# Token rows that carry the normalised value as two fp16 halves, transposed as 16-bit tiles, and eight output buffers

**Trace summary.** One profiled execution on the slowest core, in us unless ns is written; L12 is line 12 of the kernel. 1 busy time (PEld: TensorE's weight loads), 2 busy tenths in 40 slices (PEclk: granted clock), 3 DMA queues, 4 the chain that ended last, 5 costly groups with the idle time before them and its releaser, 6 DMA issues.

```text
span 862.2 us, 23424 instructions
## 1 busy us (share of the span) xinstructions
PE 704.5 (82%) x7545; PEld 492.9 (57%) x7545; DVE 618.0 (72%) x3004; ACT 431.1 (50%) x1571; POOL 307.4 (36%) x481
## 2 busy tenths in 40 slices
PE   0895898888887878888888888878873799999994
PEld 0774665544444444444545444567762587888883
DVE  5334777777777777777777777468775488888884
ACT  1113555444444444545455545145342488888882
POOL 4800112223232222222121212227877254555553
PEclk9997655555555555555555555789885899999998
DMA  4993111111111010111111110535522333333330
GB/s 129 163 230 120 32 33 44 34 42 41 33 34 39 30 43 31 43 30 43 32 42 39 34 42 18 152 105 173 167 88 99 94 98 101 100 106 104 103 95 1
DMA packets 75407, 64.38 MB, mean 75 GB/s; under 512 B 8346, under 2 KB 72193, under 8 KB 75313
## 3 DMA queue, kind: packets, MB, share of 16 engines
q1 hardware_dynamic: 67713, 50.31, 22.6%
q0 software_dynamic: 5984, 12.74, 4.0%
q10 hardware_dynamic: 1642, 0.49, 0.3%
HBM read 37.94 MB, written 27.32 MB: 76 GB/s over the span
## 4 chain that ended last, share of the span: by engine, by line
PE 42%; DVE 24%; ACT 16%; issue 8%; POOL 5%; DMA 4%; SPq 0%; DVEq 0%; POOLq 0%; ACTq 0%
PE pb L803 11%; DVE pb L1443 8%; ACT tanh_c L1116 5%; DVE h L1445 5%; ACT GC L1112 4%; POOL xs_d L669 4%; ACT S L1114 3%; PE pb L1013 3%; PE pb L840 3%; DMA Xp<-xs_d 2%; PE pb L998 2%; PE pb L866 2%; PE pb L1015 2%; PE pb L1014 2%; PE pb L1009 2%
## 5 line engine op out<-in xcount | busy, mean ns | idle before, releaser
L803 PEld LDWEIGHTS pb<-h,vp 128*128 128x128 bf16 x3840 | 142.5, 106 | 190.7 <-DVE h L1445 188.0
L803 PE MATMUL pb<-h,vp 128*128 128x32 f16 x3840 | 171.4, 190 | 54.8 <-DVE h L1445 41.6
L681 POOL DMA_INDIRECT out<-outb,out_i x91 | 89.0, 978 | 92.6 <-DVE outb L1628 85.1
L772 PE MATMUL pb<-xbuf,us 128*128 128x256 f32 x198 | 117.6, 699 | 0.0
L1112 ACT ACTIVATE GC<-pb 128x32 f32<-128x32 f32 x256 | 51.3, 200 | 130.0 <-PE pb L803 130.0
L1443 DVE TENSOR_TENSOR_SCAN pb<-S,GC 128x64 f32<-128x64 f32 x256 | 77.2, 302 | 32.6 <-ACT S L1114 18.6
L1116 ACT ACTIVATE tanh_c<-pb 128x32 f32<-128x32 f32 x256 | 50.4, 197 | 95.8 <-DVE pb L1443 95.8
L1445 DVE SCALAR_TENSOR_TENSOR h<-S,tanh_c 128x32 f16<-128x32 f32 x256 | 49.3, 192 | 67.2 <-ACT tanh_c L1116 67.2
L1219 ACT ACTIVATE Gl<-pb,pw 128x512 f32<-128x512 f32 x91 | 62.5, 687 | 25.0 <-PE pb L1000 25.0
L669 POOL DMA_INDIRECT xs_d<-stg,slot x64 | 62.6, 978 | 28.6 <-issue 17.5
L634 POOL TENSOR_TENSOR dinv<-degs,mhalf 128x2 f32<-128x2 f32 x32 | 22.2, 694 | 138.2 <-DVE degs L1391 138.2
(11 more groups left out here) (324 smaller groups left out, 1629.9 us busy)
## 6 DMA issues: line engine op xcount, KB each, us to landing
Xp<-xs_d SPq DMA_DIRECT2D x91, 130.0 KB, 2.1
adjn<-in_adj SPq DMA_DIRECT2D x32, 256.0 KB, 2.7
x_d<-x2s SPq DMA_DIRECT2D x33, 128.0 KB, 1.8
y_d<-ys SPq DMA_DIRECT2D x33, 128.0 KB, 1.8
X<-in_x SPq DMA_DIRECT2D x4, 912.0 KB, 18.5
xs_d<-zrow SPq DMA_DIRECT2D x1, 3640.0 KB, 13.8
yr<-y_d SPq DMA_DIRECT2D x8, 256.0 KB, 3.0
x2r<-x_d SPq DMA_DIRECT2D x8, 256.0 KB, 3.7
```

The source lines that it names most:

```text
L681: pool.indirect_dma_start(out_rows, bass.IndirectOffsetOnAxis(out_i[t % 4][:, 0:1], 0), outb[t % 4][:], None, bounds_check=B * T - 1, oob_ ...
L772: mm(o, us[:, q, :], xbuf[:], start=False, stop=False, skip_group_check=True)
L803: return mm(o, vp[p][:, q, :], h[:], start=False, stop=True, skip_group_check=True)
```

**Starting point.**

| what | value |
|---|---|
| median of 3 runs | 864.21 us (864.07 to 867.7) |
| the profiled execution | 864.02 us, span 862.2 us |
| busy over the span | PE 704.5 us, DVE 618.0, ACT 431.1, POOL 307.4 |
| 575 to 600 us (routing), busy of 25 us | PE 21.95, DVE 19.52, ACT 11.91, POOL 17.02; clock 0.89 |
| 625 to 650 us (routing), busy of 25 us | PE 18.68, DVE 19.46, ACT 12.75, POOL 19.07; clock 0.77 |
| 650 to 680 us (end of routing), busy of 30 us | PE 14.89, DVE 11.43, ACT 4.94, POOL 16.66; clock 0.62 |
| 760 to 800 us (pages), busy of 40 us | PE 39.47, DVE 34.02, ACT 33.35, POOL 21.08; clock 1.00 |
| L1219 gelu of 128x512 on ACT, x91 | 687 ns each |
| chain of waits, 638.92 to 670.64 us | ends in 24 sends of rows on POOL, L669, one every 1.27 us |

**Task.**

```python
# x: (32, 256, 128) after three earlier stages (a small graph stage, an LSTM of 256 steps, a graph stage)
def _L1_ffn_ref(x, gamma, beta, Wr, br, W1, b1, W2, b2):
    E, K = 8, 2
    mu = jnp.mean(x, axis=-1, keepdims=True)
    var = jnp.mean(jnp.square(x - mu), axis=-1, keepdims=True)
    xn = (x - mu) * jax.lax.rsqrt(var + EPS) * gamma + beta
    logits = jnp.einsum('bsd,de->bse', xn, Wr) + br
    top_vals, top_idx = jax.lax.top_k(logits, K)
    w = jax.nn.softmax(top_vals, axis=-1)
    ...
    for e in range(E):
        h = jax.nn.gelu(jnp.einsum('bsd,dh->bsh', xn, W1[e]) + b1[e], approximate=False)
        y_e = jnp.einsum('bsh,hd->bsd', h, W2[e]) + b2[e]
        y = y + y_e * w_full[..., e, None]
```

**Patch.** The normalised rows go, still in fp32, to a tile of their own (`xh`), which the transposes for the router read. From it ScalarE writes the fp16 upper half and VectorE the fp16 remainder into the 128 fp32 places of the row (256 fp16 values), once per block of 8 tiles. In the page stage TensorE makes two fp16 transposes of a page in place of one in fp32, and one VectorE copy of 127x256 fp16 values takes the place of ScalarE's copy and VectorE's subtraction. The output buffers and their indices go from four to eight. Some semaphores of the setup are merged.

```diff
+NOUT = 8
...
+        xh = ring("xh", 2, [P, NT, P])
...
-        outb, out_i = ring("outb", 4, [P, D]), ring("out_i", 4, [P, 1], U32)
+        outb, out_i = ring("outb", NOUT, [P, D]), ring("out_i", NOUT, [P, 1], U32)
...
+        def hi_of(tile):
+            return tile[:, :, P:P + P // 2].bitcast(F16)
+
+        def lo_of(tile):
+            return tile[:, :, P + P // 2:2 * P].bitcast(F16)
...
                 if half == 0:
                     pool.wait_ge(slot_ready, F + 1)
-                    pool.wait_ge(xh_ready, 2 * F + 1)
-                    if F == 0:
-                        pool.wait_ge(xh_first, 1)
...
-                    m = tr(XT[u][:, i * P:(i + 1) * P], stg[F % NBUF][:, 4 * u + i, P:2 * P], ident)
+                    m = tr(XT[u][:, i * P:(i + 1) * P], xh[F % 2][:, 4 * u + i, :], ident)
...
             def page_transpose(t):
                 pe.wait_ge(page_loaded[t % XR], 16 * (t // XR + 1))
-                tr(PT[t % 2], Xp[t % XR][:, P:2 * P], ident).then_inc(xt_ps, 1)
+                parts = Xp[t % XR][:, P:2 * P].bitcast(F16)
+                for i in range(2):
+                    m = tr(PT[t % 2][:, i * P:(i + 1) * P], parts[:, i * P:(i + 1) * P], identh[:])
+                m.then_inc(xt_ps, 1)
...
# ScalarE
-                    a = av(tile[:, i, P:2 * P], tile[:, i, 0:P], ACT.Identity, scale=rs_m[k][:, i:i + 1], bias=nb_m[k][:, i:i + 1])
+                    a = av(xh[k][:, i, :], tile[:, i, 0:P], ACT.Identity, scale=rs_m[k][:, i:i + 1], bias=nb_m[k][:, i:i + 1])
...
+            def upper(F):
+
+                act.wait_ge(xh_ready, 2 * F + 1)
+                if F == 0:
+                    act.wait_ge(xh_first, 1)
+                av(hi_of(stg[F % NBUF]), xh[F % 2][:], ACT.Copy).then_inc(hi_ready, 1)
...
                     normed_evacuate(2 * F + 2)
                     normed_evacuate(2 * F + 3)
+                    upper(F + 1)
                     if F + 3 < NF:
                         aggregate_evacuate(2 * F + 6)
                         aggregate_evacuate(2 * F + 7)
-
-            def page_evacuate(t):
-                act.wait_ge(xt_ps, t + 1)
-                if t >= 3:
-                    act.wait_ge(l1_ps, t - 2)
-                av(xT[t % 3][0:P - 1, 0:P], PB[6 + t % 2][0:P - 1, 0:P], ACT.Copy).then_inc(xT_ready, 1)
...
             for t in range(PAGES):
                 gelu(t)
                 gelu_upper(t)
-                if t + 2 < PAGES:
-                    page_evacuate(t + 2)
...
# VectorE
+            def lower(F):
+
+                dve.wait_ge(hi_ready, F + 1)
+                v.tensor_tensor(lo_of(stg[F % NBUF]), xh[F % 2][:], hi_of(stg[F % NBUF]), ALU.subtract)
...
             for F in range(NF):
+                if F:
+                    lower(F)
                 route(F)
+                if F == 0:
+                    lower(F)
                 assign(F)
...
-            def page_lower(t):
-                dve.wait_ge(xT_ready, t + 1)
-                v.tensor_tensor(xT[t % 3][0:P - 1, P:2 * P], PB[6 + t % 2][0:P - 1, 0:P], xT[t % 3][0:P - 1, 0:P], ALU.subtract).then_inc(xl_ready, 1)
+            def page_evacuate(t):
+                dve.wait_ge(xt_ps, t + 1)
+                if t >= 3:
+                    dve.wait_ge(l1_ps, t - 2)
+                v.tensor_copy(xT[t % 3][0:P - 1, :], PB[6 + t % 2][0:P - 1, 0:P].bitcast(F16)).then_inc(xl_ready, 1)
...
-                if t >= 4:
-                    dve.wait_ge(out_stored[t % 4], 16 * (t // 4))
+                if t >= NOUT:
+                    dve.wait_ge(out_stored[t % NOUT], 16 * (t // NOUT))
```

More of the change, by code:

```diff
@@ L148, in build @@
         ones3 = sb("ones3", [3, 2 * P], BF16)
-        onesh, trih = sb("onesh", [P, P], F16), sb("trih", [P, P], F16)
+        onesh, trih, identh = sb("onesh", [P, P], F16), sb("trih", [P, P], F16), sb("identh", [P, P], F16)
         betas = sb("betas", [P, P])
@@ L287, in build @@
          R_ready, dbc_sb, gwT_sb, bd_ready, z_ps, z_ready, h_ps, h_act, h_dve, s_ps, s_ready, sp_ps, sp_ready, z2_ps,
-         z2_ready, exp_in, exp_out, gate_ready, relu_ready, fused_ready, f_ps, x1_ready, pool_chain,
-         setup_ready, state_ready, var_a, rstd_a, dgs_ready, dgr_ready, rstd_first, var_first, tiny_ready) = (sem(n) for n in (
+         z2_ready, exp_in, gate_ready, relu_ready, fused_ready, f_ps, x1_ready, pool_chain,
+         setup_ready, state_ready, var_ready, rstd_ready, dgs_ready, roots_exps, tiny_ready) = (sem(n) for n in (
             "ln_nodes_ready", "ln_nodes_stored", "XA_loaded", "A1_ready", "Apk_ready", "Dg_ready", "adjT25_ps", "dbc_ps",
             "gwT_ps", "bp_ps", "R_ready", "dbc_sb", "gwT_sb", "bd_ready", "z_ps", "z_ready", "h_ps", "h_act", "h_dve",
-            "s_ps", "s_ready", "sp_ps", "sp_ready", "z2_ps", "z2_ready", "exp_in", "exp_out", "gate_ready", "relu_ready",
+            "s_ps", "s_ready", "sp_ps", "sp_ready", "z2_ps", "z2_ready", "exp_in", "gate_ready", "relu_ready",
             "fused_ready", "f_ps", "x1_ready", "pool_chain", "setup_ready",
-            "state_ready", "var_a", "rstd_a", "dgs_ready", "dgr_ready", "rstd_first", "var_first", "tiny_ready"))
+            "state_ready", "var_ready", "rstd_ready", "dgs_ready", "roots_exps", "tiny_ready"))
         (io_ps, g_ps, gates_ready, cell_ready, tanh_ready, h1_ready, h32_ready, h2_ready, hc_ready,
@@ L307, in build @@
          logits_ps, brg_ps, brg_ready, dif_ready, th_ready, oneh_ready, rank_ps, rank_read, count_ps, slot_ready, wrg_ready,
-         beta_ready, fold_ps, folded_w, biased, prep_ready, squares_ready, folded_ready, mx_ps, mx_ready, powers_ready, tri_ready,
+         beta_ready, fold_ps, folded_w, biased, squares_ready, folded_ready, mx_ps, mx_ready, powers_ready, tri_ready,
          whi_ready, wlo_ready, biases_ready, diag_ready_t, table_ps, table_ready,
-         xt_ps, xT_ready, xl_ready, l1_ps, gelu_ready, ghi_ready, glo_ready, l2_ps, out_ready) = (sem(n) for n in (
+         xt_ps, hi_ready, xl_ready, l1_ps, gelu_ready, ghi_ready, glo_ready, l2_ps, out_ready) = (sem(n) for n in (
             "ht_ps", "hts_ready", "c_ps", "x3_ready", "m_aggr", "rs_ready", "nb_ready", "xh_ready", "xhT_ps", "xnT_ready",
             "logits_ps", "brg_ps", "brg_ready", "dif_ready", "th_ready", "oneh_ready", "rank_ps", "rank_read",
-            "count_ps", "slot_ready", "wrg_ready", "beta_ready", "fold_ps", "folded_w", "biased", "prep_ready", "squares_ready", "folded_ready",
+            "count_ps", "slot_ready", "wrg_ready", "beta_ready", "fold_ps", "folded_w", "biased", "squares_ready", "folded_ready",
             "mx_ps", "mx_ready", "powers_ready", "tri_ready", "whi_ready", "wlo_ready", "biases_ready", "diag_ready_t", "table_ps", "table_ready",
-            "xt_ps", "xT_ready", "xl_ready", "l1_ps", "gelu_ready", "ghi_ready", "glo_ready", "l2_ps", "out_ready"))
+            "xt_ps", "hi_ready", "xl_ready", "l1_ps", "gelu_ready", "ghi_ready", "glo_ready", "l2_ps", "out_ready"))
         rows_sent = [sem(f"rows_sent{i}") for i in range(NBUF)]
@@ L319, in build @@
         x2_loaded = [sem(f"x2_loaded{i}") for i in range(NLD)]
-        out_stored = [sem(f"out_stored{i}") for i in range(4)]
+        out_stored = [sem(f"out_stored{i}") for i in range(NOUT)]
         tok = lambda a: a.rearrange("b (i s) d -> s b i d", s=TT)
@@ L377, in _ @@
                 sp.dma_start(w2st[:, :, c, :], io["L1_ffn_W2"][:, c * P:(c + 1) * P, :].rearrange("e h d -> h e d")).then_inc(ld_w, 16)
-            sp.wait_ge(prep_ready, 1)
+            sp.wait_ge(setup_ready, 2)
             sp.dma_start(b1s[:], io["L1_ffn_b1"].rearrange("e (c h) -> (e c) h", c=2)).then_inc(ld_bias, 16)
@@ L445, in _ @@
                 sp.dma_start(Xp[t % XR][:], xs_d[bass.ds(rows[t % ROWS], P), :]).then_inc(page_loaded[t % XR], 16)
-            for i in range(4):
-                sp.wait_ge(out_stored[i], 16 * len(range(i, PAGES, 4)))
+            for i in range(NOUT):
+                sp.wait_ge(out_stored[i], 16 * len(range(i, PAGES, NOUT)))
         @block.gpsimd
@@ L465, in _ @@
             pool.wait_ge(tiny_ready, 3)
-            pool.wait_ge(var_a, 1)
+            pool.wait_ge(var_ready, 1)
             link(tp.tensor_tensor(rs_a[:], mv_a[:, :, 1], bc(eps2[:, 0:1], [P, NTILE]), ALU.add))
-            tp.tensor_tensor(rs_a[:], rs_a[:], bc(mhalf[:, 0:1], [P, NTILE]), ALU.pow).then_inc(rstd_a, 1)
+            tp.tensor_tensor(rs_a[:], rs_a[:], bc(mhalf[:, 0:1], [P, NTILE]), ALU.pow).then_inc(rstd_ready, 1)
             tp.memset(S[:], 0.0).then_inc(gates_ready, 1)
@@ L510, in _ @@
             tp.memset(folded[:], 0.0)
-            tp.tensor_copy(onesh[:], ones).then_inc(prep_ready, 1)
+            tp.tensor_copy(onesh[:], ones).then_inc(setup_ready, 1)
             pool.wait_ge(gwT_sb, 1)
@@ L520, in _ @@
             for G in range(2):
-                pool.wait_ge(var_first, G + 1)
+                pool.wait_ge(var_ready, G + 2)
                 link(pw(ve_x[:], mv_x[:, :, 1], eps2[:], ALU.add))
```

(48 more changed lines are left out.)

**Effect.** The kernel needs nearly the same time, 0.47% more.

| | before | changed |
|---|---|---|
| median of 21 runs | 865.56 us (862.14 to 868.08) | 869.37 us (866.58 to 872.04) |
| changed / before | | 1.0047, 95% interval 1.0034 to 1.0059 |
| profiled execution, span | 864.02, 862.2 us | 869.31, 867.4 us |
| first send of rows starts | 578.60 us | 579.68 us |
| first send to the end of the last | 93.0 us | 97.6 us |

The kernel became 0.47% slower. It was forecast at 862.5 us (855 to 869). The stage rows tell where: of the 5.2 us between the two profiled spans, 1.1 us lie before the first send of rows, 4.6 us between the first and the last, and the page stage, which should have paid for it, is 0.4 us shorter.

A forecast was written before the change was run, and what follows sets the result against it. The prediction took TensorE to be full in the pages, with VectorE nearly level, and TensorE to wait for VectorE's routing. Pages -6 us and routing +5 us gave about 863 us; it predicted 862.5 us, range 855 to 869.

The forecast's parts named there:

- the size of the loss in routing: Routing: VectorE's added subtraction, about 1.2 us per block, shows in about four of eight blocks and costs 4 to 6 us.
- The path given for it: Routing: the subtraction, behind ScalarE's upper-half copy, stands before the routing that TensorE waits for, 13.8 us over eight blocks.
- the last 24 sends: Routing: the last three blocks are held by GpSimd's 24 sends, 1.27 us apart, which hide the subtraction.
- The copy on ScalarE: Routing: ScalarE's upper-half copy, estimated at 1.3 us, precedes VectorE's subtraction.
- 0.10 us saved per page on TensorE: Pages: two fp16 transposes take about 0.11 us where the fp32 one holds TensorE 0.21, saving 0.10 us per page.
- The term of 5 to 7 us: Pages: after the loop through both engines gives some back, 0.05 to 0.08 us gained for each of 91 pages.
- the forecast's own sum: Whole kernel: page gain and routing loss nearly cancel, -6 + 5 us, giving about 863 us.
- VectorE's copy: Pages: the copy of 127x256 replacing VectorE's 0.28 us subtraction of 127x128 was estimated at 0.40 us.
- bad case: Subtraction exposed in all blocks up to the sixth at 1.5 us or more, longer copy cancels transpose gain: 870 us.
- good case: Pages: a copy no longer than the subtraction lets TensorE keep 0.10 us, 9 us in all, ending near 858 us.
- TensorE is full in the pages: Pages: TensorE is busy 39.47 of 40 us at full clock, about 1.88 us per page.
- The dropped copy on ScalarE: Pages: removing ScalarE's copy gains nothing because it is not on the path; no size given.

**Why the prediction was wrong.**

**The main cause.** The change put a VectorE subtraction of 128x1024 (1.22 us, both operands in SBUF) into each of the eight blocks of routing, and this made routing 4.6 us longer (93.0 to 97.6 us; a second trace of either routing gave 94.2 and 98.1), while the page stage, which the change was to shorten, stayed at 168 us (168.6 to 168.2). With the subtraction left out, the kernel took 1.0015 of before in place of 1.0047.

**It costs on two paths at once.** Two loops of routing are about equally long. In one, VectorE's choice of experts releases TensorE's ranks, projection and scores of the next block; the subtraction stood in front of it. The other is GpSimd's row of sends and powers (of the variance, for the normalisation), 11.8 us a block without a pause; a send that began within the first 0.3 us of the subtraction took 1.77 to 2.00 us instead of 0.96 and ended 0.83 us after the subtraction did, while a send already under way was not lengthened. Reading the subtraction's second operand from PSUM took the hold off GpSimd, and GpSimd then waited up to 2.9 us for VectorE's slots: 1.0048. Moving the subtraction behind the choice of experts freed that path, and GpSimd, still held up, became the limit at 12.74 us a block: 1.0053. Only both together returned the time, 1.001, with the same 1.21 us of VectorE work per block (the second operand then held other data). The Trainium skill, "SBUF — State Buffer", section "Who interferes with whom" (The single rule), says that a VectorE instruction with two SBUF inputs contends with a GpSimd instruction that reads SBUF; the traces agree for sends and for powers.

**Right, in part by luck: the size of the loss in routing.** It was put at 4 to 6 us, and 4.6 was measured (3.4 to 5.1 with the second traces); the subtraction was put at 1.2 us and took 1.22. The path given for it, VectorE in front of what TensorE waits for, is one of the two; GpSimd's was not in the forecast, so the size came out right without half of its mechanism. That the last 24 sends would hide the subtraction was nearly right: up to the first of them the changed kernel had lost 3.7 us, and they took 32.9 us in place of 31.9, almost all of it one send of 1.77 us, since GpSimd is itself slowed there. The copy on ScalarE took 1.05 us (estimated 1.3) and cost nothing that shows: the kernel without the subtraction still had it, and its routing took the 94.2 us that routing without the copy took at nearly the same clock.

**The step that failed: 0.10 us saved per page on TensorE.** The forecast took 0.21 us, from the start of the fp32 transpose to the start of the bias matmul, for what the transpose costs, and put 0.11 for two fp16 ones. But that step holds some 0.10 us which stay. Done twice, the fp32 transposes start 0.11 to 0.12 us apart, and with one fp16 transpose in place of two the step fell from 0.21 to 0.15 or 0.16 us. One fp32 tile costs 0.11 to 0.12, two fp16 tiles twice 0.05 to 0.06: at most 0.01 us was saved, and the step was 0.21 us again after the change (0.217 and 0.208 averaged over the pages). The term of 5 to 7 us measured 0.4, which is less than two executions of the same page code differ by. Without it the forecast's own sum gives 4 to 6 us slower, and 3.8 us between the two medians came.

**A second error, without effect: VectorE's copy.** It was estimated at 0.40 us for 127x256 fp16 values and took 0.28, no more than the subtraction of 127x128 before it. The forecast had said that a copy no longer than the subtraction would leave TensorE the whole 0.10 us and end near 858 us; there was no gain to leave. So the 869.4 us near its bad case, 870 us, is no credit to that case: it had the longer copy give the transposes' gain back.

**Two sums that do not come out.** From the 864.2 us before, the good case (9 us gained, 5 lost) gives 860 us and not 858. The bad case, 1.5 us in each of six blocks and no gain, gives at least 873 and not 870. And the range, to 869 us, had no room for the case in which only the pages' gain stays out: 864.2 + 5 is 869.2.

**"TensorE is full in the pages" was too strong.** With a second fp32 transpose, 0.12 us more per page on TensorE, a page grew by 0.048 us (1.880 to 1.928); the rest came out of steps that had air, that in front of layer 1 above all (0.116 to 0.081 us on average). With one fp16 transpose fewer, 0.05 to 0.06 us less, the page stage fell by 0.04 to 0.06 us a page, so that here nearly all of it may have come back. In the kernel before, layer 1 of most second pages waited and began 0.06 to 0.09 us after VectorE's last operation of the page. The program's order offers a reason for the smaller growth: from layer 1 of one page through layer 2, the combine, the gelu's lower half and VectorE's copy to layer 1 two pages on there is one transpose, so a loop of two pages sees it once. No run isolated it, and it stays open. The dropped copy on ScalarE, 0.26 us a page, became idle time in front of the gelus (25.0 to 56.2 us) and was not on the path, as forecast. The eight output buffers and the merged semaphores of the setup were not tried alone.

**The rest.** The first send of rows started 1.1 us later. Of this, 0.6 us had arisen before GpSimd's first power of routing (561.53 to 562.15 us), but the same code of the kernel before gave 562.05 us there in another execution. From that power to the first send it was 17.1 us without the subtraction, in three traces, and 17.5 us with it. The kernel whose subtraction stands behind the choice of experts and reads PSUM, 1.001 of before, can't be told from the kernel before.

**What to carry to other kernels.**

The cost of an instruction on a pipelined engine is the step between two of its kind, not the step to whatever comes next, which can hold a gap that stays; look for a place in the same trace where several stand in a row. Before adding a VectorE operation with two SBUF operands beside a GpSimd that is never idle, count most of its duration on GpSimd too (0.8 to 1.1 of 1.22 us here), and look at GpSimd's mean times after. When two paths are about equally long, taking the cost off one shows nothing: a null result of one edit does not clear the suspect until the other path has been relieved as well.

**What the runs showed of the hardware.**

- A GpSimd indirect send of 128 rows took 0.96 us alone, and 1.77 to 2.00 us when it began within the first 0.3 us of a VectorE subtraction of 1.22 us with two SBUF operands: it ended 0.83 us after the subtraction's end (0.82 to 0.84 in all sixteen sends that began during one). One that had begun before the subtraction, once by only 0.02 us, kept its 0.96 us. A GpSimd power of 128x8 took 1.67 us, and up to 2.73 when it began during the subtraction. With one of the operands in PSUM the subtraction took the same time (1,217 ns) and the sends kept their 0.96 us.
- A 128x128 fp32 transpose and two fp16 transposes of the same bytes cost TensorE nearly the same at full clock: 0.11 to 0.12 us and 0.11 us.
- VectorE's copy of 127x256 fp16 values from PSUM took 0.28 us, as long as its subtraction of 127x128 fp32 values from PSUM.
